# Expert weight copies on ScalarE, rings of sixteen rows, three gathers to two scatters

## What was changed

The weight copies move from VectorE to ScalarE and get four places in place of two; ScalarE's code is written out for all tiles. Both rings grow from 4 to 16 rows and move into memory shared with the attention's exponentials, with four semaphores each, so that a DMA waits for the one four before it to have landed. GpSimd issues six gathers, then ten turns of scatter, gather, gather, scatter, gather, then the remaining 16 scatters. The kernel before gathers 37 tiles in the main part, the changed one 36. The memset of the weights' padding moves ahead of a wait.

```diff
-RING = 4
+RING = 16
+FLIGHT = 4
+AHEAD = 6
+WEIGHTS = 4
...
-        xg = sb("xg", [P, RING, D], F32)
-        wcur = sb("wcur", [P, 2, 2, HC * P], F32)
-        yt = sb("yt", [P, RING, D], F32)
+        wcur = sb("wcur", [P, WEIGHTS, 2, HC * P], F32)
...
+        xg = shared[:, 0:RING * D].rearrange("p (r d) -> p r d", d=D)
+        yt = shared[:, K2 * T:K2 * T + RING * D].rearrange("p (r d) -> p r d", d=D)
...
+            def copy_weights(j):
+                if j >= WEIGHTS:
+                    act.wait_ge(s.up, j - WEIGHTS + 1)
+                off = load_offset(mybir.EngineType.Activation, 0, j)
+                w = Wgu[:, :, :].rearrange("p e n -> p (e n)")
+                nc.scalar.copy(wcur[:, j % WEIGHTS, :, 0:F], w[:, bass.ds(off, 2 * F)].rearrange("p (g n) -> p g n", g=2)).then_inc(s.wcur, 1)
...
-            def tile(j, r, more=2):
+            def tile(j, more=2):
                 if more >= 1:
-                    silu(j + 1, r + 1)
+                    silu(j + 1, j + 1)
                 if more >= 2:
-                    copy_x(j + 2, r + 2)
+                    copy_x(j + 2, j + 2)
+                if more >= 3:
+                    copy_weights(j + 3)
                 act.wait_ge(s.y_ps, j + 1)
...
-            for r in range(2):
-                copy_weights(r, r)
             with dve.Fori(0, MAIN_TILES // 2) as n:
                 for r in range(2):
                     mult(n * 2 + r, r)
-                    copy_weights(n * 2 + (r + 2), r)
...
             def gather(j):
                 if j >= RING:
                     pool.wait_ge(s.xgT_ps, j - RING + 1)
+                if j >= FLIGHT:
+                    pool.wait_ge(s.xg[j % FLIGHT], 16 * (j // FLIGHT))
...
             def scatter(j):
                 pool.wait_ge(s.y, j + 1)
+                if j >= FLIGHT:
+                    pool.wait_ge(s.y_out[j % FLIGHT], 16 * (j // FLIGHT))
...
-            for j in range(RING):
+            for j in range(AHEAD):
                 gather(j)
             pool.wait_ge(s.idx, 2)
-            for j in range(MAIN_TILES):
-
-                if j + RING < MAIN_TILES + 1:
-                    gather(j + RING)
+            turns = (MAIN_TILES - AHEAD) // 3
+            for k in range(turns):
+                scatter(2 * k)
+                gather(AHEAD + 3 * k)
+                gather(AHEAD + 3 * k + 1)
+                scatter(2 * k + 1)
+                gather(AHEAD + 3 * k + 2)
+            for j in range(2 * turns, MAIN_TILES):
                 scatter(j)
```

More of the change, by code:

```diff
@@ L268, in macaron_block @@
         safe = sb("safe", [1, 1], I32)
-        smax, snext = yt[:, 0:2, :], yt[:, 2:4, :]
-        sparts = xg[:, :, :].rearrange("p (a b) n -> p a b n", b=2)
+        spare = wcur[:, :, :, :].rearrange("p a b n -> p (a b n)").rearrange("p (r n) -> p r n", n=P)
+        smax, snext = spare[:, 0:2, :], spare[:, 2:4, :]
+        sparts = spare[:, 4:8, :].rearrange("p (a b) n -> p a b n", b=2)
         zeros32 = sb("zeros32", [PARTS * H, P], F32)
@@ L331, in __init__ @@
                 self.z = sem(f"{n}_z")
-                self.xg = [sem(f"{n}_xg{s}") for s in range(RING)]
+                self.xg = [sem(f"{n}_xg{s}") for s in range(FLIGHT)]
                 self.xgT_ps = sem(f"{n}_xgT_ps")
@@ L341, in __init__ @@
                 self.y = sem(f"{n}_y")
-                self.y_out = [sem(f"{n}_y_out{s}") for s in range(RING)]
+                self.y_out = [sem(f"{n}_y_out{s}") for s in range(FLIGHT)]
                 self.y_done = sem(f"{n}_y_done")
@@ L588, in route_vector @@
                 nc.vector.tensor_tensor(OB[:, :, q], slot_h[:, :, q], bc(place_h[:, 1:2, q], [P, P, NT]), ALU.is_equal).then_inc(s.onehot, 1)
+            nc.vector.memset(wcur[:, :, :, F:], 0.0)
             dve.wait_ge(s.slots, 1)
@@ L656, in tile_transpose_x @@
         def tile_transpose_x(pe, s, j, r):
-            pe.wait_ge(s.xg[r % RING], (j - r % RING) * (16 // RING) + 16)
+            pe.wait_ge(s.xg[r % FLIGHT], (j - r % FLIGHT) * (16 // FLIGHT) + 16)
             nc.tensor.transpose(PS[:, 0, 0:P], xg[:, r % RING, :], ident).then_inc(s.xgT_ps, 1)
@@ L666, in tile_gate_up @@
                 for n in range(HC):
-                    last = nc.tensor.matmul(PS[:, bank, n * P:(n + 1) * P], wcur[:, r % 2, half, n * P:(n + 1) * P], xgT[:, r % 2, :],
+                    last = nc.tensor.matmul(PS[:, bank, n * P:(n + 1) * P], wcur[:, r % WEIGHTS, half, n * P:(n + 1) * P], xgT[:, r % 2, :],
                                             start=True, stop=True)
@@ L696, in tile @@
                 tile_down(pe, s, j, r, down)
[L698 to L703, removed]
+            with pe.Fori(0, MAIN_TILES // RING) as n:
+                for r in range(RING):
+                    tile(n * RING + r, r)
+            for j in range(MAIN_TILES // RING * RING, MAIN_TILES):
+                tile(j, j % RING, more=min(2, MAIN_TILES - 1 - j))
             with pe.If(load_few(mybir.EngineType.PE) == 0):
+                tile_transpose_x(pe, s, MAIN_TILES, MAIN_TILES)
                 tile_gate_up(pe, s, MAIN_TILES, MAIN_TILES)
@@ L707, in experts_tensor @@
                 for j in range(MAIN_TILES, SLOT_TILES):
-                    tile(j, j % STEP, more=min(2, SLOT_TILES - 1 - j))
+                    tile(j, j % RING, more=min(2, SLOT_TILES - 1 - j))
         def experts_scalar(act, s):
@@ L721, in silu @@
                 nc.scalar.activation(sg[:, r % 2, :], PS[:, GATE_BANK[r % 2], 0:HC * P], ACT.Silu).then_inc(s.silu, 1)
-            def tile(j, r, more=2):
+            def tile(j, more=2):
                 if more >= 1:
-                    silu(j + 1, r + 1)
+                    silu(j + 1, j + 1)
                 if more >= 2:
-                    copy_x(j + 2, r + 2)
+                    copy_x(j + 2, j + 2)
+                if more >= 3:
+                    copy_weights(j + 3)
                 act.wait_ge(s.y_ps, j + 1)
-                if not (isinstance(j, int) and j < RING):
-                    act.wait_ge(s.y_out[r % RING], (j - r) * (16 // RING))
-                nc.scalar.copy(yt[:, r % RING, :], PS[:, Y_BANK[r % 2], 0:D]).then_inc(s.y, 1)
+                if j >= RING:
+                    act.wait_ge(s.y_out[j % FLIGHT], 16 * ((j - RING) // FLIGHT + 1))
+                nc.scalar.copy(yt[:, j % RING, :], PS[:, Y_BANK[j % 2], 0:D]).then_inc(s.y, 1)
+            act.wait_ge(s.woff, 1)
+            act.wait_ge(wexp_in, 5 * 16)
+            copy_weights(0)
+            copy_weights(1)
             copy_x(0, 0)
@@ L735, in experts_scalar @@
             copy_x(1, 1)
[L736 to L742, removed]
+            copy_weights(2)
+            for j in range(MAIN_TILES):
+                tile(j, more=min(3, MAIN_TILES - 1 - j))
             act.wait_ge(s.woff, 1)
             with act.If(load_few(mybir.EngineType.Activation) == 0):
+                copy_weights(MAIN_TILES)
+                copy_weights(MAIN_TILES + 1)
+                copy_x(MAIN_TILES, MAIN_TILES)
                 silu(MAIN_TILES, MAIN_TILES)
                 copy_x(MAIN_TILES + 1, MAIN_TILES + 1)
+                copy_weights(MAIN_TILES + 2)
                 for j in range(MAIN_TILES, SLOT_TILES):
-                    tile(j, j % RING, more=min(2, SLOT_TILES - 1 - j))
+                    tile(j, more=min(3, SLOT_TILES - 1 - j))
         def experts_vector(dve, s):
@@ L771, in experts_vector @@
                     mult(n * 2 + r, r)
-                    copy_weights(n * 2 + (r + 2), r)
+            dve.wait_ge(s.woff, 1)
             with dve.If(load_few(mybir.EngineType.DVE) == 0):
@@ L775, in experts_vector @@
                     mult(j, j % 2)
-                    if j + 2 < SLOT_TILES:
-                        copy_weights(j + 2, j % 2)
         def experts_gpsimd(pool, s, f):
@@ L783, in gather @@
                     pool.wait_ge(s.xgT_ps, j - RING + 1)
+                if j >= FLIGHT:
+                    pool.wait_ge(s.xg[j % FLIGHT], 16 * (j // FLIGHT))
                 nc.gpsimd.indirect_dma_start(xg[:, j % RING, :], None, xn_dram[f], bass.IndirectOffsetOnAxis(idx[:, 0, j:j + 1], 0)
-                                             ).then_inc(s.xg[j % RING], 16)
+                                             ).then_inc(s.xg[j % FLIGHT], 16)
             def scatter(j):
                 pool.wait_ge(s.y, j + 1)
+                if j >= FLIGHT:
+                    pool.wait_ge(s.y_out[j % FLIGHT], 16 * (j // FLIGHT))
                 nc.gpsimd.indirect_dma_start(y_dram[f], bass.IndirectOffsetOnAxis(idx[:, 1, j:j + 1], 0), yt[:, j % RING, :], None,
-                                             bounds_check=NO_ROW - 1, oob_is_err=False).then_inc(s.y_out[j % RING], 16)
+                                             bounds_check=NO_ROW - 1, oob_is_err=False).then_inc(s.y_out[j % FLIGHT], 16)
             pool.wait_ge(s.idx, 1)
             pool.wait_ge(s.xn_out, 32)
-            for j in range(RING):
+            for j in range(AHEAD):
                 gather(j)
```

(11 more changed lines are left out.)

## The computation

```python
def ffn(x):                      # 9 experts, each token goes to its top 2
    probs = softmax(x @ Wr)
    topk_w, topk_idx = top_k(probs, 2); topk_w /= sum(topk_w)
    gate = silu(einsum('th,ehi->tei', xf, Wg))        # H 128, I 352
    hidden = gate * einsum('th,ehi->tei', xf, Wu)
    return einsum('tei,eih,te->th', hidden, Wd, cw)   # cw: 0 for experts not chosen

x = x + 0.5 * ffn(layernorm(x))
x = x + attention(layernorm(x))  # query = content + rope part, softmax over 2048 keys
x = x + 0.5 * ffn(layernorm(x))
```

## The kernel as it stood

| what | before |
|---|---|
| median of 3 runs | 809.36 us |
| the profiled execution, its time / its span | 809.4 us / 807.3 us |
| busy, share of the span: PE / PEld / DVE / ACT / POOL | 88% / 42% / 62% / 71% / 25% |
| mean granted TensorE clock | 0.95 |
| chain that ended last: PE / issue / ACT / DMA / POOL / DVE | 57% / 12% / 9% / 8% / 6% / 6% |

### One profiled run, no edit

One profiled execution on the slowest core, in us unless ns is written; L12 is line 12 of the kernel. 1 busy time (PEld: TensorE's weight loads), 2 busy tenths in 40 slices (PEclk: granted clock), 3 DMA queues, 4 the chain that ended last, 5 costly groups with the idle time before them and its releaser, 6 DMA issues.

```text
span 807.3 us, 14658 instructions
## 1 busy us (share of the span) xinstructions
PE 709.7 (88%) x4864; PEld 342.9 (42%) x4865; DVE 498.7 (62%) x696; ACT 576.0 (71%) x810; POOL 198.9 (25%) x198
## 2 busy tenths in 40 slices
PE   7389998496899999999999999999999994999980
PEld 5278887243222222222222222222222244788870
DVE  3734443678458766966786686669668757534433
ACT  4533333332799999999999999999999965333332
POOL 4157776256000000000000000000000001677762
PEclk9989999598699999999999999999999995999995
DMA  9611111315210110010011001000100001111114
GB/s 294 211 39 45 47 47 47 121 61 174 67 51 17 41 37 19 28 41 29 11 40 40 20 19 40 32 11 37 40 0 0 1 1 52 39 49 44 47 46 160
DMA packets 23732, 43.23 MB, mean 54 GB/s; under 512 B 4258, under 2 KB 15622, under 8 KB 22480
## 3 DMA queue, kind: packets, MB, share of 16 engines
q1 hardware_dynamic: 17872, 30.51, 11.5%
q0 software_dynamic: 4672, 9.06, 3.9%
q10 hardware_dynamic: 1152, 3.20, 1.2%
HBM read 30.89 MB, written 12.32 MB: 54 GB/s over the span
## 4 chain that ended last, share of the span: by engine, by line
PE 57%; issue 12%; ACT 9%; DMA 8%; POOL 6%; DVE 6%; ACTq 1%; SPq 0%; POOLq 0%; DVEq 0%
PE PS L1253 25%; PE PS L1226 18%; ACT shared L1294 7%; PE PS L667 4%; POOL xg L784 4%; DMA xg<-xn_dram,idx 3%; PE PS L914 3%; PE PS L676 2%; POOL y_dram L789 2%; PE PS L481 1%; DMA shared<-y_dram 1%; DMA xn_dram<-XN 1%; DVE X L845 1%; PE PS L659 1%; DMA y_dram<-yt,idx 1%
## 5 line engine op out<-in xcount | busy, mean ns | idle before, releaser
L1294 ACT ACTIVATE shared<-PS 128x1024 f32<-128x1024 f32 x480 | 443.6, 1108 | 4.9 <-PE PS L1226 3.9
L1253 PE MATMUL PS<-shared,vslot 128*32 128x512 f32 x1920 | 256.9, 608 | 0.1
L1226 PE MATMUL PS<-qslot,kslot 64*128 64x512 f32 x1024 | 206.2, 466 | 7.9 <-ACT shared L1294 6.8
L1226 PEld LDWEIGHTS PS<-qslot,kslot 64*128 64x128 f32 x1024 | 87.1, 186 | 250.9 <-ACT shared L1294 243.7
L502 POOL TENSOR_SCALAR XN<-X,mv,rstd 128x128 f32<-128x128 f32 x9 | 7.6, 848 | 497.4 <-DVE shift L459 492.1
L667 PE MATMUL PS<-xgT,wcur 128*128 128x128 f32 x864 | 114.2, 283 | 5.1 <-DVE wcur L762 1.7
L1340 DVE SCALAR_TENSOR_TENSOR XNT<-XNT,cosT 128x2048 f32<-128x2048 f32 x48 | 110.0, 2292 | 1.6
L667 PEld LDWEIGHTS PS<-xgT,wcur 128*128 128x128 f32 x864 | 103.3, 194 | 13.9 <-issue 10.9
L755 DVE TENSOR_TENSOR hidT<-PS,sg 128x384 f32<-128x384 f32 x72 | 40.1, 557 | 109.5 <-PE PS L667 109.5
L1349 DVE STREAM_TRANSPOSE sg<-PS 128x512 f32<-128x512 f32 x16 | 11.5, 717 | 118.8 <-PE PS L1253 118.8
L784 POOL DMA_INDIRECT xg<-xn_dram,idx x74 | 73.2, 989 | 41.7 <-issue 20.7
(11 more groups left out here) (176 smaller groups left out, 497.8 us busy)
## 6 DMA issues: line engine op xcount, KB each, us to landing
kslot<-k_dram SPq DMA_DIRECT2D x30, 256.0 KB
shared<-y_dram SPq DMA_DIRECT2D x16, 256.0 KB, 5.2
qslot<-q_dram SPq DMA_DIRECT2D x31, 128.0 KB
xn_dram<-XN SPq DMA_DIRECT2D x4, 512.0 KB, 5.7
k_dram<-shared SPq DMA_DIRECT2D x4, 512.0 KB, 3.8
q_dram<-shared SPq DMA_DIRECT2D x8, 256.0 KB, 2.9
Wgu<-in_L_ffn_Wg SPq DMA_DIRECT2D x1, 1584.0 KB, 10.0
Wgu<-in_L_ffn_Wu SPq DMA_DIRECT2D x1, 1584.0 KB, 14.2
```

The costliest lines, as they stand in the source:

```text
L1226: last = nc.tensor.matmul(PS[:, TAKE * (t % BUFS) + j, :], kslot[rows, r, kt * P:(kt + 1) * P].bitcast(F32R), qslot[rows, r, c_ // RG * CH ...
L1253: last = nc.tensor.matmul(PS[32 * c_:32 * c_ + 32, V_BANK[r], :], weights, powers, start=(at == 0), stop=(at == NT - 1))
L1294: nc.scalar.activation(EXP[:, u:u + TAKE, :], PS[:, b:b + TAKE, :], ACT.Exp, scale=LN2).then_inc(exped, 1)
```

## Expected

GpSimd's issue of gathers and scatters was taken to bound both expert stages; savings of 1.3, 1.3, 1.8 and 1.9 us make 6.3 a stage, 12.6 in all, so 809.4 - 12.6, or 797 us, range 790 to 804.

## Measured

New time over old: 0.985, so faster.

The kernel with the change takes 795.53 us, the median of four runs (793.38 to 796.48), beside 808.10 us for the kernel before on the same chip: a ratio of 0.985, with a 95% interval of 0.982 to 0.988. It is 12.6 us faster, where 797 us was forecast.

What follows compares the result with a forecast made beforehand.

Steps and rivals of the forecast that it cites:

- GpSimd sets the pace, not TensorE: Both expert stages: a tile costs GpSimd at least 2.59 us in gather and scatter, TensorE 2.42, ScalarE about 1.0.
- One gather less, 1.3 us a stage: GpSimd's path in each expert stage: one gather of the 37 goes, saving 1.3 us.
- Idle before the first scatter: GpSimd in each expert stage: a sixth gather goes into the idle 3.52 us before the first scatter, saving 1.3 us.
- Idle near the end: Last scatters' 2.08 us wait for the last tile goes, with gathers ahead and 16 scatters queued: 1.8 us a stage.
- Lengthened issues: Gathers and scatters of 989 and 1045 ns return to 970 and 1010 without VectorE's copies: 1.9 us a stage.
- the forecast's sentence that another order makes an indirect DMA no cheaper: GpSimd in the expert stages: rings of 16 and another order leave each indirect DMA's cost unchanged.
- The floor of 36 gathers and 36 scatters near 93 us a stage: GpSimd's 36 gathers and 36 scatters keep each expert stage near 93 us at least.
- ScalarE keeps up: Expert tiles: the weight copy adds at most 0.9 us, ScalarE has 1.9 us a tile, under TensorE's 2.42.
- The case named for a slower kernel: Weight copy before ScalarE's output copy: tile 2.9 us, stages end some 8 us later, about 825 us; slower over 1%: 0.06.
- TensorE finishes some 8 us early: Expert stages: TensorE finishes some 8 us before the last scatter, and nothing waits for it.
- the prediction's 3.8 (twice 1.9): The gain from issues no longer lengthened by VectorE's weight copies, 1.9 us in each of two expert stages.
- the forecast's other terms: Each expert stage: one gather less 1.3 us, sixth gather into idle time 1.3, last scatters' wait gone 1.8.

## Afterwards

### Why the prediction held, and where a step was off

The main cause of the 12.6 us: in the expert stages the time is the sum of GpSimd's issues of indirect DMAs and its idle time, and the change takes one issue and three kinds of lost time out of each stage, 6.2 us in the first and 6.7 in the second by the timelines (102.26 to 96.06 and 101.30 to 94.62 us). The proof that this sum is the time: with nothing changed but nine gathers ahead of the first scatter in place of six, the kernel took 789.03 us, 6.5 us less than 795.53, and the stages lost 6.0 us, of which 5.8 were the idle time before the first scatter.

That the forecast of 12.6 us came out to the tenth is partly luck. The terms below missed by up to 0.7 us each, some up and some down, and the 95% interval of the ratio, 0.982 to 0.988, is a gain of 10 to 15 us.

- **GpSimd sets the pace, not TensorE.** Held. TensorE went from 2.42 us busy a tile to 2.10, and its last output came 12 us before the last scatter; none of that shows in the time. With the weight copies alone moved to ScalarE, rings and order as before, the kernel took 804.27 us, 4.0 us under the 808.23 beside it, and GpSimd's idle times before the first scatter and near the end had not shrunk.
- **One gather less, 1.3 us a stage.** Held by the count, 73 issues to 72 of 0.97 us with 0.30 us before it; not tried by itself.
- **Idle before the first scatter, predicted 1.3 us less, measured 1.0 in both stages.** The sixth gather filled 1.25 us, but the first scatter came later, counted from the first gather: 9.90 us in place of 9.65 in the second stage. In the changed kernel ScalarE makes a fourth weight copy before it copies the first output rows, which TensorE had ready 0.45 us earlier; that step was not in the sum. It is not all: with the weight copies put back on VectorE the first scatter of the second stage came at 9.89 us too, and over the kernels with six gathers ahead that figure lay between 9.7 and 10.2 us.
- **Idle near the end, predicted 1.8 us, measured 1.8.** Held. With one gather to one scatter and still six ahead 0.6 and 0.3 us came back, and the time was 796.34 us, so the depth of the start took most of this wait away and the order of three to two the rest. That run's stages were 2.1 and 0.8 us longer than the changed kernel's all the same, which a shorter stretch between them hid in its time.
- **Lengthened issues, predicted 1.9 us a stage from the means, measured 2.2 and 2.6.** The mechanism was right: the move of the copies alone gave 1.5 and 2.0 us. The rest, 0.7 a stage, is not contention, and it goes against the forecast's sentence that another order makes an indirect DMA no cheaper: an issue behind one of its own kind is 0.03 us shorter, and in the new order more of them are (gathers 0.94 against 0.97, scatters 0.98 against 1.01).
- **The floor of 36 gathers and 36 scatters near 93 us a stage.** Held nearly: with nine gathers ahead and no idle time left a stage took 92.3 to 92.4 us.
- **ScalarE keeps up.** Held: 779 ns for the weight copy against at most 0.9 predicted, 1.8 us a tile in all with SiLU's 490 and two short copies of 265, under TensorE's 2.10. The case named for a slower kernel, a tile of 2.9 us because the weight copy stands in ScalarE's order before the output copy, did not come: ScalarE was 80% busy (15.99 of 20 us) and TensorE waited for nothing in that stretch.
- **TensorE finishes some 8 us early.** Off: it was 12 us. The 2.42 us a tile counted as TensorE's need held short waits within a busy stretch; unhindered it needs 2.10. It cost nothing as nothing waits there. But the forecast's own numbers didn't give 8 us: 36 tiles of 2.42 us from the first transpose on, 3.1 us into the second stage, would have ended 90 us into it (an estimate), 3 us before its last scatter at 93.6. That the tiles stayed clear of the scatters by so much is owed to the 2.10 us, which was not forecast.

The parts don't add. Rings, order and 36 gathers with the copies still on VectorE took 804.51 us, 3.7 less than the kernel before beside it; the copies' move alone gave 4.0; both together give 12.6. The reason lies in where the copies fall. In the kernel before a tile is paced by its gather, so VectorE's copy keeps to a few places of GpSimd's rhythm, mostly harmless ones: 24 of the 72 scatters began 0.6 us after a copy and took the plain 1.01 us, and only 6 began 0.1 us after one and took 1.30. Once the tiles run ahead at their own pace, the copies fall anywhere: 21 of the 144 issues began 0.1 us after one. So in the changed kernel the place of the copies is worth 9.0 us (804.51 to 795.53), where the prediction's 3.8 (twice 1.9) was about what they cost in the kernel before, 3.5. For the whole change and for the move of the copies alone the 3.8 was the right term. For rings, order and 36 gathers alone the forecast's other terms would have promised 8.8 us, and 3.7 came: the copies that stayed cost more than before.

That it is the copy itself was shown by adding one that nothing needs to the changed kernel: from memory on chip to memory on chip the kernel took 805.01 us, from PSUM, although longer (648 against 517 ns), 795.39. What happens is told by two stretches of the kernel before, the timeline of VectorE's copies and GpSimd's issues:

```profile
720.84 0.97 POOL L784 DMA_INDIRECT xg<-xn_dram,idx  x1 [0.30 <-issue]
...
721.49 0.66 DVE L762 COPY wcur<-Wgu 128x704 f32 x1
...
722.12 1.01 POOL L789 DMA_INDIRECT y_dram<-yt,idx  x1 [0.30 <-issue]
...
727.06 0.53 DVE L762 COPY wcur<-Wgu 128x704 f32 x1
...
727.30 1.16 POOL L789 DMA_INDIRECT y_dram<-yt,idx  x1 [0.30 <-issue]
```

The scatter that begins at 727.30, 0.24 us after a copy, takes 1.16 us in place of 1.01. The copy that begins at 721.49, 0.65 us into a gather, is itself lengthened, 0.66 us in place of 0.53, and the gather keeps its 0.97. Of the copies of that kernel, the 28 that began 0.6 to 0.7 us into an issue took 0.63 to 0.69 us. That the two exclude each other at certain moments of the issue is how I read these rows; no run looks inside an issue. Nor does it go simply by who began first: a copy that begins 0.4 to 0.5 us into an issue lengthens the issue, by about 0.1 us.

The Trainium skill, "SBUF — State Buffer", section "Who interferes with whom", has a rule for this: VectorE and GpSimd share one pair of ports as an exclusive lock, a copy on VectorE in a mode with two ports holds it, and the writing of DMA descriptors by GpSimd waits, while "PE and ACT never wait on anyone". The traces agree in kind: both directions of the wait are seen above, a PSUM source doesn't disturb (means of 967 and 1001 ns, as without it), and neither do ScalarE's copies, which took 0.78 us wherever they fell. In size they show less than a full exclusion: an issue lasts about 1 us and overlaps a whole copy in places at no cost to either (a copy begun 0.3 us into an issue: both plain), so it looks as if only some moments of an issue needed the ports, and the longest issue met was 1.35 us in place of 1.01.

### What to carry to other kernels

Add up the issues and the idle time of the engine that issues the indirect DMAs, and compare that sum with the stage: if they match, gathers issued earlier into its idle time are worth their full length and a quicker tile nothing, whatever the chain's shares say. Keep VectorE's memory-to-memory copies away from an engine that issues indirect DMAs without a pause, by ScalarE or a PSUM source. And price such contention again after the rhythm changes, as how often the two meet depends on what paces them. Here the same copies cost 3.5 us in one kernel and 9.7 in the other.

### What the runs showed of the hardware that was not expected

- The same VectorE copy beside the same issues cost 1.5 to 2.0 us a stage in one rhythm, 4 to 5.5 in another.
- An issue's lengthening goes by the moment of the copy. In the two kernels with free-running tiles and copies on chip, copies that began 0.1 us before an issue lengthened it by about 0.3 us, those that began 0.2 us before it by about 0.2, those that began 0.4 to 0.5 us into it by about 0.1, most others not at all.
- An indirect DMA's issue is 0.03 us shorter behind one of its own kind (gathers 0.94 and 0.97 us, scatters 0.98 and 1.01). Why is open.
